# Routing each batch inside the attention, expert rows in fixed regions, results scattered from the last chunk

## The edit

`route_phase` and `combine_phase` are gone. Each batch is routed inside the attention, 5 to 7 units after its last unit: `turn_output`, `logits` and `ranks` on TensorE, `squares`, `output_features` and `sent_copies` on ScalarE, `top_two` and `places` on VectorE, `send` on GpSimd. A row now carries its token's number (`XW = D + 1` columns) and goes to a region of 1024 rows that belongs to its expert; the whole table is filled with dummy rows ahead of it. After the last batch SyncE loads 23 tiles from the regions, each at an address read from memory, still inside the attention's block. The first weight chunk is loaded after the last query projection. The expert steps are written out instead of looped, read `xsT` without a copy, and load one offset each. In the last chunk each finished tile is scattered to its tokens' places, which are then read back in order and added. The key split goes beside layer 0's expert steps.

```diff
+            sp.wait_ge(q_full[ring.bank("Q", G - 1)], ring.uses("Q", G - 1) + 1)
+            sp.dma_start(g["ring"][:, 0:CHUNK_W], g["wm_in"][lay.n][0]).then_inc(g["ring_loaded"][lay.n], 16)
+            sp.wait_ge(src_ok, 1)
+            sp.wait_ge(sent, NB * 2 * TS * 16)
+            for t in range(NSLOT):
+                r = sp.value_load(g["src"][0:1, t:t + 1], min_val=0, max_val=(NXS - 1) * P)
+                sp.dma_start(g["rows"][:, t, :], g["xs_dram"][lay.n][bass.ds(r, P), :]).then_inc(g["row_in"][t], 16)
...
+            def send(b):
+                for k in range(2):
+                    for t in range(TS):
+                        nc.gpsimd.indirect_dma_start(
+                            g["xs_dram"][lay.n], bass.IndirectOffsetOnAxis(ap=slot[:, b, i:i + 1], axis=0),
+                            xd[k][:, t, :], None).then_inc(sent, 16)
...
-            for u in range(G + 4):
+            for u in range(G + Y_AT + 3):
+                for c in range(NB):
+                    at = u - (c + 1) * U
+                    if at == Y_AT:
+                        turn_output(c)
+                    if at == Y_AT + 1:
+                        logits(c)
+                    if at == Y_AT + 2:
+                        ranks(c)
...
+            for t in range(NSLOT):
+                pool.wait_ge(added, (C - 1) * NSLOT + t + 1)
+                nc.gpsimd.indirect_dma_start(g["ys_dram"][lay.n], bass.IndirectOffsetOnAxis(ap=home[:, t:t + 1], axis=0),
+                                             acc[:, t, 0:D], None).then_inc(back, 16)
...
+            sp.wait_ge(back, 16 * NSLOT)
+            for q in range(NT // 2):
+                for k in range(2):
+                    sp.dma_start(planes[k][:, 2 * q:2 * q + 2, :],
+                                 g["ys_dram"][lay.n][k * NB * S + 2 * q * P:k * NB * S + 2 * (q + 1) * P, :].rearrange("(t p) d -> p t d", p=P)
+                                 ).then_inc(got[k][q], 16)
...
+                if lay.n == 0 and s in KEYS_AT:
+                    split_keys(dve, KEYS_AT.index(s))
...
-            "xs_dram": [nc.dram_tensor(f"xs{n}", (NSLOT * P, D), F32, kind="Internal").ap() for n in range(2)],
+            "xs_dram": [nc.dram_tensor(f"xs{n}", (NXS * P, XW), F32, kind="Internal").ap() for n in range(2)],
-                phase(route_phase, lay)
-                phase(expert_phase, lay)
-            phase(combine_phase, lay)
+            fenced(RING + -(-ROWS // 32) * 32, expert_phase, lay)
```

More of the change, by code:

```diff
@@ L47 @@
 NEG = -1.0e30
+XW = D + 1
+NXS = (NE + 1) * NB * S // P
 QW, KW = 2048, 512
@@ L231, in __init__ @@
         self.number = {}
-        for t in range(-1, NB * lay.units):
+        for t in range(-1, NB * lay.units + Y_AT + 3):
             if 0 <= t and t + 2 < NB * lay.units:
@@ L261, in take, with high_weights @@
         return sorted(self.number[j] for j in self.number if j[0] in "KQ").index(self.number[job])
+def high_weights(g, first, n):
+    if first >= WO0:
+        return g["whi_o"][:, first - WO0:first - WO0 + n]
+    return g["whi_qkv"][:, first:first + n]
 def split_high(nc, g, act, n, p):
@@ L287, in front_phase, with weights @@
     ring = Ring(lay)
-    wat = [g["whi"], g["wlo"]]
+    def weights(part, first, n):
+        return high_weights(g, first, n) if part == 0 else g["wlo"][:, first:first + n]
     xr = scratch(f"{tag}_xr", [P, TS, D])
@@ L335, in front_phase @@
     MIX = 1 + TS
+    xd = [scratch(f"{tag}_xd{k}", [P, TS, XW]) for k in range(2)]
+    yTr = scratch(f"{tag}_yTr", [P, KB, S])
+    junk = scratch(f"{tag}_junk", [P, D])
+    ms = scratch(f"{tag}_ms", [P, NT])
+    ms1 = scratch(f"{tag}_ms1", [P, NT])
+    r3 = scratch(f"{tag}_r3", [P, NT])
+    logit = scratch(f"{tag}_logit", [P, NT, NE])
+    best = scratch(f"{tag}_best", [P, NT, 8])
+    arg = scratch(f"{tag}_arg", [P, NT, 8], U32)
+    argf = scratch(f"{tag}_argf", [P, NT, 2])
+    hot = [scratch(f"{tag}_hot{k}", [P, NT, NE]) for k in range(2)]
+    both = scratch(f"{tag}_both", [P, NT, NE])
+    held = scratch(f"{tag}_held", [P, NT + 1, NE])
+    pos = scratch(f"{tag}_pos", [P, TS, NE])
+    mine = scratch(f"{tag}_mine", [P, 2 * TS, NE])
+    slot = scratch(f"{tag}_slot", [P, NB, 2 * TS], U32)
+    slotf = scratch(f"{tag}_slotf", [P, 2 * TS])
+    count = scratch(f"{tag}_count", [P, NE])
+    fills = scratch(f"{tag}_fills", [1, NE, NT])
+    tiles = scratch(f"{tag}_tiles", [1, NE])
+    end = scratch(f"{tag}_end", [1, NE])
+    passed = scratch(f"{tag}_passed", [1, NSLOT, NE])
+    skipped = scratch(f"{tag}_skipped", [1, NSLOT, NE])
+    expert = scratch(f"{tag}_expert", [1, NSLOT])
+    begun = scratch(f"{tag}_begun", [1, NSLOT])
+    tile_row = scratch(f"{tag}_tile_row", [1, NSLOT])
+    capped = scratch(f"{tag}_capped", [1, NSLOT])
+    gap = scratch(f"{tag}_gap", [P, 3, NT])
+    squared = sem(f"{tag}_squared")
+    rms = sem(f"{tag}_rms")
+    sent_rows = sem(f"{tag}_sent_rows")
+    ids_in = sem(f"{tag}_ids_in")
+    y_turned = sem(f"{tag}_y_turned")
+    pick2 = sem(f"{tag}_pick2")
+    slot_ok = sem(f"{tag}_slot_ok")
+    sent = g["sent"][lay.n]
+    count_mm = sem(f"{tag}_count_mm")
+    tail = sem(f"{tag}_tail")
+    src_ok = sem(f"{tag}_src_ok")
+    exp_ok = sem(f"{tag}_exp_ok")
+    placed = sem(f"{tag}_placed")
+    cleared = sem(f"{tag}_cleared")
+    PICK2, WEIGHTS = 10, 17
     means = sem(f"{tag}_means")
@@ L368, in front_phase, with _ @@
     with nc.Block() as block:
-        if lay.n == 0:
-            @block.sync
-            def _(sp):
+        @block.sync
+        def _(sp):
+            if lay.n == 0:
                 sp.dma_start(wqk, g["wqk_in"]).then_inc(loaded, 16)
@@ L646, in _ @@
                     split_high(nc, g, act, 1, p)
-            for u in range(G + 3):
+            for u in range(G + Y_AT + 2):
                 if u < G:
@@ L662, in _ @@
                     turned(u - 2)
-                if u >= 3:
+                if 3 <= u < G + 3:
                     high_output(u - 3)
+                for c in range(NB):
+                    at = u - (c + 1) * U
+                    if at == Y_AT - 1:
+                        squares(c)
+                    if at == Y_AT:
+                        output_features(c)
+                    if at == Y_AT + 1:
+                        sent_copies(c)
+            act.wait_ge(tail, WEIGHTS - 3)
+            nc.scalar.activation(wgt[:, 2, :], gap[:, 1, :], ACT.Exp).then_inc(exp_ok, 1)
         def dest(job):
@@ L729, in _ @@
             rope("Q", 1)
-            for u in range(G + 1):
-                if u >= 1:
+            for u in range(G + Y_AT + 3):
+                if 1 <= u < G + 1:
                     divide(u - 1)
@@ L743, in _ @@
                             rope("K", c, n)
+                for c in range(NB):
+                    at = u - (c + 1) * U
+                    if at == Y_AT:
+                        mean_squares(c)
+                    if at == Y_AT + 2:
+                        send(c)
         @block.vector
@@ new lines, in places @@
+            def places(b):
+                j, at = ring.bank("R", b), slice(b * TS, (b + 1) * TS)
+                dve.wait_ge(q_full[j], ring.uses("R", b) + 1)
+                base = con[:, C_EROW:C_EROW + NE].rearrange("p (o e) -> p o e", o=1).to_broadcast([P, TS, NE])
+                nc.vector.tensor_tensor(pos, psQ[j][:, 0:TS * NE].rearrange("p (t e) -> p t e", t=TS), base, ALU.add).then_inc(q_free[j], 1)
+                dve.wait_ge(q_free[j], ring.uses("R", b) + 1)
+                for k in range(2):
+                    nc.vector.tensor_tensor(mine[:, k * TS:(k + 1) * TS, :], hot[k][:, at, :], pos, ALU.mult).then_inc(placed, 1)
+                dve.wait_ge(placed, 3 * b + 2)
+                nc.vector.tensor_reduce(slotf, mine, AX_X, ALU.add).then_inc(placed, 1)
+                dve.wait_ge(placed, 3 * (b + 1))
+                nc.vector.tensor_copy(slot[:, b, :], slotf).then_inc(slot_ok, 1)
@@ L917, in _ @@
                 rounds(1, 4, EARLY)
-            for u in range(G + 4):
+            for u in range(G + Y_AT + 3):
                 b, at = divmod(u, U)
-                if u >= 4:
+                if 4 <= u < G + 4:
                     low_output(u - 4)
@@ L962, in key_rows @@
     stored = sem("k_stored")
[L964 to L991, removed]
@@ new lines, in fetch, with store, scalar @@
+    def fetch(sp, b):
+        if b >= 2:
+            sp.wait_ge(left, 2 * (b - 1))
+        sp.dma_start(rep[b % 2], g["ctx_rep_in"][b]).then_inc(loaded[b % 2], 16)
+    def store(sp, b):
+        sp.wait_ge(left, 2 * (b + 1))
+        sp.dma_start(g["keys_dram"][b].rearrange("p h t -> p (h t)"), part[b % 2]).then_inc(stored, 16)
+        sp.wait_ge(stored, 16 * (b + 1))
+    def scalar(act, n):
+        b = n // 2
+        act.wait_ge(loaded[b % 2], 16 * (b // 2 + 1))
+        if n % 2:
+            act.wait_ge(left, n)
+        elif b >= 2:
+            act.wait_ge(stored, 16 * (b - 1))
```

(182 more changed lines are left out.)

494 lines of the change are left out of this document (241 added, 253 removed).

## The program it belongs to

```python
logits = xt @ gate_w
topv, topi = jax.lax.top_k(logits, TOPK)        # TOPK = 2, 8 experts
probs = jax.nn.softmax(topv, axis=-1)
...
for e in range(E):
    h = jax.nn.silu(xt @ w1[e]) * (xt @ w3[e])  # relu in layer 1
    out = out + w[:, e:e + 1] * (h @ w2[e])     # then the residual is added
```

## Where the time went without the edit

| what | us |
|---|---|
| median of the runs | 1372.97 |
| the profiled execution | 1378.57 |
| its span | 1376.2 |
| TensorE busy from 1075 to 1348 us (layer 1's expert steps), granted clock 0.99 | 263.73 of 273 |
| TensorE busy from 320 to 350 us (routing of layer 0) | 0 of 30 |
| TensorE busy from 110 to 280 us (attention of layer 0) | 168.10 of 170 |
| VectorE's key split, 8 operations of 128x2048, mean of one | 2.35 |
| ScalarE's key rounding, 8 operations, mean of one | 1.90 |

### One profiled run, no edit

One profiled execution on the slowest core, in us unless ns is written; L12 is line 12 of the kernel. 1 busy time (PEld: TensorE's weight loads), 2 busy tenths in 40 slices (PEclk: granted clock), 3 DMA queues, 4 the chain that ended last, 5 costly groups with the idle time before them and its releaser, 6 DMA issues. The chain is left out here.

```text
span 1376.2 us, 23612 instructions
## 1 busy us (share of the span) xinstructions
PE 1100.9 (80%) x6416; PEld 765.5 (56%) x6417; DVE 742.7 (54%) x2628; ACT 590.2 (43%) x1649; POOL 401.3 (29%) x559
## 2 busy tenths in 40 slices
PE   3579999970499960799948999999970799999990
PEld 1568888860355530244336777777760456655650
DVE  6799997737233335788544556565532433333333
ACT  5244555533122210698737676766730222222220
POOL 4274545415200014333146343433324100000004
PEclk9999999985699995599969999999985799999996
DMA  9000000027700112411000000000042604040014
GB/s 352 34 1 1 1 2 1 2 119 290 287 4 0 35 64 83 186 58 57 12 0 2 1 2 1 1 2 2 2 182 73 261 0 183 0 183 0 0 51 128
DMA packets 32466, 91.60 MB, mean 67 GB/s; under 512 B 2432, under 2 KB 26304, under 8 KB 29696
## 3 DMA queue, kind: packets, MB, share of 16 engines
q1 hardware_dynamic: 29312, 82.21, 15.7%
q0 software_dynamic: 3072, 8.39, 2.0%
HBM read 67.00 MB, written 19.40 MB: 63 GB/s over the span
## 5 line engine op out<-in xcount | busy, mean ns | idle before, releaser
L1245 PE MATMUL bank<-ring,e_xf 128*128 x552 | 264.8, 603 | 12.4 <-DVE e_xf L1330 10.9
L590 ACT ACTIVATE a_p<-a_p,a_nmax 128x128 f32<-128x128 f32 (+1 forms) x384 | 170.1, 444 | 170.1 <-DVE a_nmax L875 170.1
L706 POOL TENSOR_TENSOR a_p<-a_p,a_rinv 128x256 f32<-128x256 f32 x192 | 155.5, 831 | 232.8 <-DVE a_rinv L883 232.8
L1296 ACT ACTIVATE e_up<-bank 128x256 f32<-128x256 f32 x138 | 52.9, 383 | 308.7 <-PE bank L1245 308.7
L1336 DVE TENSOR_TENSOR e_hid<-e_up,bank 128x256 f32<-128x256 f32 x138 | 58.1, 421 | 191.7 <-ACT e_up L1296 191.7
L1245 PEld LDWEIGHTS bank<-ring,e_xf 128*128 128x128 f32 x552 | 105.0, 193 | 92.2 <-issue 84.6
L1376 POOL DMA_INDIRECT c_rows<-ys,slot x32 | 30.6, 957 | 415.8 <-PEq L1371 406.6
L433 PE MATMUL bank<-a_yb,whi 128*128 128x256 f32 x640 | 137.7, 311 | 9.7 <-POOL wlo L273 6.8
L1263 PE MATMUL bank<-ring,e_hidT 128*128 x552 | 142.3, 380 | 2.0 <-ACT e_hidT L1302 2.0
L875 DVE CUSTOM_DVE_ANT_0 a_p<-bank,con 128x128 f32<-128x128 f32 (+1 forms) x384 | 115.4, 352 | 42.9 <-issue 42.6
L433 PEld LDWEIGHTS bank<-a_yb,whi 128*128 128x128 f32 x640 | 105.4, 199 | 34.8 <-issue 31.0
(11 more groups left out here) (187 smaller groups left out, 1954.1 us busy)
## 6 DMA issues: line engine op xcount, KB each, us to landing
ring<-wm SPq DMA_DIRECT2D x6, 6144.0 KB, 18.3
wraw<-wa SPq DMA_DIRECT2D x10, 1024.0 KB, 12.1
xs<-zero SPq DMA_DIRECT2D x2, 2944.0 KB, 28.6
k_rep<-ctx_rep SPq DMA_DIRECT2D x4, 1024.0 KB, 8.6
x_xslot<-x_xq SPq DMA_DIRECT2D x16, 256.0 KB, 2.6
ys<-e_acc SPq DMA_DIRECT2D x2, 1536.0 KB, 5.9
e_acc<-xs SPq DMA_DIRECT2D x2, 1408.0 KB, 10.0
keys<-k_part SPq DMA_DIRECT2D x4, 512.0 KB, 2.7
```

The lines of the kernel that those rows point to most:

```text
L590: nc.scalar.activation(p, p, ACT.Exp, scale=-1.0, bias=nmax[u % 3][:, k:k + 1], accum_out=total[u % 3][:, k:k + 1]).then_inc(expd, 1)
L706: nc.gpsimd.tensor_tensor(p, p, r[:, :, k:k + 1].to_broadcast([P, 2, n]), ALU.mult).then_inc(p_ok, 1)
L1245: mm = nc.tensor.matmul(psH[par][:], xf[par][:, k, :], ring[:, bass.ds(w + k * 2 * CF, 2 * CF)], start=(k == 0), stop=(k == KB - 1))
```

## On the chip

The kernel now needs 2.6% less time.

The changed kernel takes 1338.41 us (median of 4 runs, 1334.26 to 1340.21) against 1373.72 us before: 0.9738 of the time, 95% interval 0.9713 to 0.9763.

A forecast was written before the change was run, and what follows sets the result against it. TensorE was taken to bound the expert steps and most of the attention. Gains of 21 and 25 us ahead of the steps and 9 to 10 at each end, 65 us, less 10 for routing, gave 55 off: 1318 us, range 1294 to 1342.

The forecast's parts named there:

- the cost inside the attention: Attention of both layers: routing three batches each costs 10 us in all, about 1 us matmuls and 1 us waits a batch.
- Ahead of the steps: From the attention's last sum to the first expert step: 21 us less in layer 1, 25 us in layer 0.
- 23 new loads on SyncE: Before the block ends: 23 tiles, each an address load and an issue, about 0.9 us apiece or 21 us.
- The key split beside the steps: Layer 0: the split, 8 times 2.35 us on VectorE, fits beside a 3 us step on TensorE.
- At the ends: From the last step to each layer's end: one scatter, first plane, adding and output, 9 to 10 us less.
- a way to the other side: Attention waits 10 us a batch, row loads 1.5 us, code waits 50 us: about 1395 us; chance of slower 0.04.
- 50 us of waits for code in the unrolled steps: Expert steps, written out: 50 us more of waits for code, one part of the slower case of about 1395 us.

## Afterwards

### Why the prediction was right or wrong

The forecast was 1318 us with 1294 to 1342 as its range; 1338.41 was measured, against 1373.72 before. The direction and the reasons for the gain held, and one term, the cost inside the attention, was far too small.

**The main cause of the gain.** The kernel is faster because serial work left the stretches in which TensorE has nothing to do. From the attention's last sum to the first expert activation the time fell from 82.0 to 52.0 us in layer 0 and from 72.2 to 46.6 in layer 1; from the last activation to the end of a layer's mixture from 32.0 to 19.8 and from 34.8 to 20.5. With all scatters of finished tiles put behind the last step, and nothing else changed, the ends took 46.9 and 47.9 us and the kernel 1394.5, which shows that the overlap with the last chunk's steps carries the gain at the ends. With all routing put behind the attention again the kernel took 1333.2 us, a little less than the changed one. So of the 56 us won ahead of the steps 34 were bought by the move into the attention and paid for there; the other 22 remain in that run, with the key split beside the steps, the first weights loaded early, the batches' routing staggered, and a block less. How they divide among these was not tried apart. So of the 40.7 us between the two traces the ends give 26.5, the largest part, and the 22 ahead of the steps give the rest, less 7 us lost in the steps.

**Ahead of the steps.** Forecast: 21 and 25 us less in the two layers, the expert steps included. Measured: 25.6 and 30.0 less up to the first activation, and 2.9 and 3.9 given back in the steps, so 22.7 and 26.1. Close, and for its reason: four stores for sixteen (1.27 us from one to the next), against 23 new loads on SyncE, said to be 0.9 us each and measured at 1.11. With fixed addresses instead of loaded ones a row load took 0.47 us and the kernel 1311.2, so that price was real and on the path.

**The key split beside the steps** was said to fit there. Near enough: most steps of layer 0 keep the 3.02 us or 2.80 us of layer 1's, and a step with a key operation is lengthened by about 0.4 us at most. The steps' added time is mostly the turning of the rows, which was a pass of its own and now adds 0.22 us to some 19 of the first 21 steps; the steps themselves ran at 2.80 us before and after.

**At the ends.** Forecast 9 to 10 us less each, measured 12.2 and 14.3. The mechanism was right, the size too small: the sum began with the first gather and left out what stood ahead of it, the store of the last sums and the end of a block. In layer 1 that part, from the last activation to the first gather, took 8.6 us, and in its place 4.3 us now lie from the last activation to the last scatter.

**Inside the attention: the step that failed.** The prediction put 10 us for six batches, "about 1 us of matmuls and 1 us of waits a batch", with GpSimd's stores. Measured were 34.7 us, and the term that was mis-sized is the waits. It saw the work and missed the order: the attention's projections and the routing take turns on two PSUM banks, and for the first two batches of a layer the change places the routing jobs (all three in layer 0, two of three in layer 1) in units that already have a query projection and a job of the next batch's preparation. The third job needs the bank of the first, which VectorE empties late (one such wait was 3.7 us). With the routing of the first three batches moved to other units the routing cost 21 us, and the kernel took 1322.9 instead of 1338.4. With GpSimd's stores of three batches left out alone it still cost 31.7 us, so they are not the main cause; with both it cost 9.5, and TensorE stood still no longer than before the change. So the routing's own matmuls cost 9.5 us, where the prediction had 6, and 25 us come from waits, of which TensorE's added standing still is 17. Behind four of the waits its granted clock was 0.50 for at least 3.2 us each, where the kernel before had 1.00; by an estimate from these lengths, half of the four stretches was lost, some 6 to 7 us.

The prediction named a way to the other side: engines waiting for one another in their fixed order, 10 us a batch, 1.5 us for a row load, and 50 us of waits for code in the unrolled steps. The first is what happened, at 5.8 us a batch; a row load took 1.11 us; and no waits for code show, as the steps without the turning of rows start 2.80 us apart, as before. The sum given there was also wrong: its parts make 1446 us, and the 1395 stated is what they make without the waits for code.

Too small a gain at the ends (7.5 us) and in the other stretches (3 us) hid a part of the 25 us missed in the attention. That the time fell inside the range, 4 us from its upper end, is therefore luck; without these two it would have come out above.

### What to carry to other kernels

Work moved from an idle stretch into a full one must be placed by the buffers it takes turns on, not by its length: count the jobs per unit against the banks, and ask who empties the bank that the last job needs. A wait on a full engine can cost more than its length: here TensorE's granted clock halved behind four of them. A transfer whose address is loaded costs its sequencer the load and the register work too, here 1.11 us against 0.47; with a list of them in front of a barrier, that sum is on the path. Stores of finished tiles belong beneath the steps that make the next ones.

### What the runs showed of the hardware

GpSimd's indirect stores slow down beside VectorE's long operations. In the kernel before, layer 0's sixteen stores ran beside the key split; its timeline, GpSimd and VectorE:

```profile
324.44 0.98 POOL L1157 DMA_INDIRECT xs<-r_xn,slot  x1 [0.30 <-issue]
...
324.67 4.62 DVE L990 SCALAR_TENSOR_TENSOR k_rep<-k_part,con,k_rep 128x2048 f32<-128x2048 bf16 x2
...
325.72 2.13 POOL L1157 DMA_INDIRECT xs<-r_xn,slot  x1 [0.30 <-issue]
...
337.21 1.96 POOL L1157 DMA_INDIRECT xs<-r_xn,slot  x1 [0.30 <-issue]
...
339.47 0.96 POOL L1157 DMA_INDIRECT xs<-r_xn,slot  x1 [0.30 <-issue]
```

A store takes 1.96 us while VectorE works on 128x2048 elements, and 0.96 once it has ended: 6 us over the six stores that ran beside it. Layer 1 has the same stores without a key split, and there VectorE is idle from the third on: each takes 0.96 or 0.97 us. The Trainium skill, page "SBUF — State Buffer", section "SBUF: two separate sides", has a rule that bears on this: GpSimd shares a port pair with VectorE, and the one that comes second waits until the other's instruction ends, when VectorE runs in a two-port mode, or when it has two SBUF inputs and GpSimd's operation reads SBUF. The key operation has two SBUF inputs. The trace fits the rule in that the stores are longer only where a key operation was running when they began, and the store that began 0.23 us ahead of the first one took 0.98 us. But no run here took the key operations away alone, so the cause is argued and not shown.
